# Experts' up projection in one f32 product, a reordered attention front, and a later fill of the value tile

## The diff under test

The weight and activation splits go; the up projection of each expert is one f32 product. In the attention front q and k are projected first, softplus runs ahead of the phases, the mean of its square is kept once per head and token (64 numbers per partition for each of q and k), and its inverse root is spread back over the channels by GpSimd and TensorE and multiplied into the amplitude. The sign bit is set by an integer operation in place of two f32 operations. The fill of the value tile waits until the rows of the first expert stage are normalised.

```diff
-                    if b and 1 <= slot < 5:
-                        splits.round(act, slot - 1)
...
-                if n == J - 2:
-                    splits.low(pool, 0)
...
-                if n < 3:
-                    splits.low(pool, n + 1)
...
# attention, TensorE
             def mean(s):
                 pe.wait_ge(square_ready, s + 1)
-                mm(ps_mean[s], consts[:, MEAN:MEAN + P], soft[:, s, :], start=True, stop=True).then_inc(mean_done, 1)
+                for t in range(TC):
+                    last = mm(ps_mean[s][:, t * H:(t + 1) * H], soft[:, s, t * P:(t + 1) * P], head_means, start=True, stop=True)
+                last.then_inc(mean_done, 1)
+
+            def spread_inverse(s):
+                pe.wait_ge(expanded, s + 1)
+                for t in range(TC):
+                    last = mm(ps_mean[s][:, t * P:(t + 1) * P], of_channel[:, s, t * P:(t + 1) * P], ident[:], start=True,
+                              stop=True)
+                last.then_inc(inverse_spread, 1)
...
+            def project_angles(s):
+                at = (W_QP, W_KP)[s]
+                mm(ps_a[:, s, :], w[:, at:at + P], xT[:], start=True, stop=True).then_inc(phase_done, 1)
...
-            keep_busy(nc, ps_b[:, 3, :], quiet, 6)
+            keep_busy(nc, ps_a[:, 3, :], quiet, 4)
+            mean(Q)
+            project_angles(Q)
+            mean(K)
+            project_angles(K)
             pe.wait_ge(linear_kept, 2)
             place(K, LIN, (0, 1))
...
+            spread_inverse(Q)
+            spread_inverse(K)
...
+            pe.wait_ge(weights_ready, 2)
             place(K, LIN, (2, 3))
+            place(Q, SIN)
             place(Q, COS)
-            place(Q, SIN)
+            place(K, SIN)
             place(K, COS)
-            place(K, SIN)
# attention, ScalarE
+            for s in range(2):
+                exp_of_size(s)
+            for s in range(2):
+                act.wait_ge(softplus_ready, s + 1)
+                fn(linear[:, s, :], ps_b[:, s, :], ACT.Copy).then_inc(linear_kept, 1)
+            act.wait_ge(mean_done, 2)
+            fn(inverse[:], ps_b[:, 2:4, 0:TC * H], ACT.Ln, bias=col[:, EPS]).then_inc(log_mean_done, 1)
+            act.wait_ge(log_mean_done, 1)
+            fn(inverse[:], inverse[:], ACT.Exp, scale=-0.5).then_inc(inverse_done, 1)
+            nc.scalar.preload_act_table_set("silu_and_others")
             ... (tanh, sine and cosine of the phases follow)
-            for s in range(2):
-                act.wait_ge(mean_done, s + 1)
-                fn(phase[:, s, :], ps_mean[s], ACT.Ln, bias=col[:, EPS]).then_inc(log_mean_done, 1)
-                act.wait_ge(log_mean_done, s + 1)
-                fn(phase[:, s, :], phase[:, s, :], ACT.Exp, scale=-0.5).then_inc(inverse_done, 1)
# attention, GpSimd
+            for s in range(2):
+                pool.wait_ge(inverse_done, 1)
+                nc.gpsimd.tensor_copy(of_channel[:, s, :].rearrange("p (n d) -> p n d", d=HD),
+                                      inverse[:, s, :].unsqueeze(2).broadcast_to([P, TC * H, HD])).then_inc(expanded, 1)
# attention, VectorE
+            v.wait_ge(inverse_spread, 1)
+            stt(amp[:, Q, :], amp[:, Q, :], col[:, LAMBDA], ps_mean[Q], ALU.mult, ALU.mult).then_inc(weights_ready, 1)
+            v.wait_ge(inverse_spread, 2)
+            tt(amp[:, K, :], amp[:, K, :], ps_mean[K], ALU.mult).then_inc(weights_ready, 1)
             for s in range(2):
-                v.wait_ge(inverse_done, s + 1)
-                for n in (COS, SIN):
-                    v.wait_ge(weighed, 2 * s + n)
-                    tt(features[:, s, n, :], features[:, s, n, :], phase[:, s, :], ALU.mult).then_inc(circle_ready, 1)
+                v.wait_ge(weights_ready, s + 1)
+                for one, done in ((sine, sine_done), (cosine, cosine_done)):
+                    v.wait_ge(done, s + 1)
+                    tt(one[:, s, :], one[:, s, :], amp[:, s, :], ALU.mult).then_inc(circle_ready, 1)
# experts
                 for k in range(HC):
-                    mm(ps_h[e % 2][:, k, :], experts.w1_high[:, part(k)], x_high[:], start=True, stop=False)
-                    mm(ps_h[e % 2][:, k, :], experts.w1_low[:, part(k)], x_high[:], start=False, stop=False)
-                for k in range(HC):
-                    last = mm(ps_h[e % 2][:, k, :], experts.w1_high[:, part(k)], x_low[:], start=False, stop=True)
+                    last = mm(ps_h[e % 2][:, k, :], w1[:, part(k)], xT[:], start=True, stop=True)
                 last.then_inc(up_done, 1)
...
             def _(pool):
+                pool.wait_ge(norm.normed, norm.number * norm.NORMED + TC)
                 stacks.fill(pool)
...
-            if half_ahead:
-                take_low(0)
             v.wait_ge(kept, 2)
             norm.scale(v, 1)
-            if not half_ahead:
-                take_low(0)
-            take_low(1)
...
-            moe_phase(nc, block, "moe0", rows, splits, norms[1], kept, (4, 1), half_ahead=True, following=norms[2],
+            moe_phase(nc, block, "moe0", rows, experts, norms[1], kept, (4, 2), half_ahead=True, following=norms[2],
```

More of the change, by code:

```diff
@@ L13 @@
 BF16 = mybir.dt.bfloat16
+I32 = mybir.dt.int32
 AX_X = mybir.AxisListType.X
@@ L270, in scale, with rwkv_phase @@
                                          ALU.subtract, ALU.mult).then_inc(self.normed, 1)
-def rwkv_phase(nc, block, rows, loads, sums, norm, following, splits, first, rest):
+def rwkv_phase(nc, block, rows, loads, sums, norm, following, first, rest):
     x, ident, quiet = rows.x, rows.ident, rows.quiet
@@ L952, in attention_phase @@
         MEAN, SPREAD, MASK = 0, P, 4 * P
-        LAMBDA_RAW, MINUS_ROW, LAMBDA, ONE, EPS, QUARTER, TANH_LAMBDA = (slice(n, n + 1) for n in range(7))
+        LAMBDA_RAW, MINUS_ROW, LAMBDA, ONE, EPS, QUARTER, TANH_LAMBDA, SIGN = (slice(n, n + 1) for n in range(8))
         v_ones = stacks.v_ones
@@ L966, in attention_phase @@
         o_norm = norm.xn[:].rearrange("p (t c) -> p t c", t=TC)
+        inverse, of_channel = sb("inverse", [P, 2, TC * H]), sb("of_channel", [P, 2, T])
+        head_means = consts[:, MEAN:MEAN + P].rearrange("p (h d) -> p h d", d=HD)[:, :, 0]
         probs = sb("probs", [P, BUFFERS, GH, PT])
@@ L987, in attention_phase @@
         exp_of_size_done, log_done, softplus_ready = sem("exp_of_size_done"), sem("log_done"), sem("softplus_ready")
-        square_ready, mean_done, log_mean_done, inverse_done = sem("square_ready"), sem("mean_done"), sem("log_mean_done"), sem("inverse_done")
-        weighed, circle_ready = sem("weighed"), sem("circle_ready")
+        square_ready, mean_done, inverse_done, inverse_spread = sem("square_ready"), sem("mean_done"), sem("inverse_done"), sem("inverse_spread")
+        weights_ready, circle_ready = sem("weights_ready"), sem("circle_ready")
         placed, kept_by_act, kept_by_dve = sem("placed"), sem("kept_by_act"), sem("kept_by_dve")
         scored, maxima_taken = sem("scored"), sem("maxima_taken")
+        log_mean_done, expanded = sem("log_mean_done"), sem("expanded")
         cleared, maxima_turned, with_max_ready = sem("cleared"), sem("maxima_turned"), sem("with_max_ready")
@@ L1013, in place @@
                 if n != LIN:
-                    pe.wait_ge(circle_ready, 2 * s + n)
+                    pe.wait_ge(circle_ready, 2 * s + (1 if n == SIN else 2))
                 for g in groups:
@@ L1017, in place @@
                     last = mm(placed_in[s][:, g, :], consts[part, SPREAD + n * P:SPREAD + (n + 1) * P], features[part, s, n, :],
-                              start=(n == LIN), stop=(n == SIN))
-                    if n == SIN:
+                              start=(n == LIN), stop=(n == COS))
+                    if n == COS:
                         last.then_inc(placed, 1)
@@ L1176, in _ @@
                 cols = slice(half * HT, (half + 1) * HT)
-                for s, at in enumerate((W_QP, W_KP)):
-                    last = mm(ps_a[:, s, cols], w[:, at:at + P], xT[:, cols], start=True, stop=True)
+                for s, at in enumerate((W_Q, W_K)):
+                    last = mm(ps_b[:, s, cols], w[:, at:at + P], xT[:, cols], start=True, stop=True)
                     if half:
-                        last.then_inc(phase_done, 1)
-            for s, at in enumerate((W_Q, W_K)):
-                mm(ps_b[:, s, :], w[:, at:at + P], xT[:], start=True, stop=True).then_inc(linear_done, 1)
+                        last.then_inc(linear_done, 1)
+            keep_busy(nc, ps_a[:, 3, :], quiet, 3)
             for t in range(TC):
@@ L1185, in _ @@
             last.then_inc(v_done, 1)
-            keep_busy(nc, ps_b[:, 3, :], quiet, 6)
+            keep_busy(nc, ps_a[:, 3, :], quiet, 4)
[3 more added lines that the diff above has]
+            project_angles(K)
             pe.wait_ge(linear_kept, 2)
             place(K, LIN, (0, 1))
-            pe.wait_ge(exp_of_size_done, 1)
-            keep_busy(nc, ps_b[:, 3, :], quiet, 3)
```

(91 more changed lines are left out.)

## The computation

```
x = x + rwkv(layernorm(x))           # 16 heads of 8, scan over 512 tokens
x = x + experts(layernorm(x))        # 8 experts, top 2 of the router
x = x + attention(layernorm(x))
x = x + experts(layernorm(x))

attention:
  q, k, v = x@Wq, x@Wk, x@Wv
  amp(t)  = softplus(t) / sqrt(mean over the head's 8 channels of softplus(t)**2 + 1e-6)
  phi     = pi * tanh(x @ Wqp),  and the same with Wkp for k
  scores  = (q.k + lam*(amp(q)cos(phi_q).amp(k)cos(phi_k) + amp(q)sin(phi_q).amp(k)sin(phi_k))) / sqrt(8)
  causal softmax, times v, times Wo
experts:
  out = sum over e of gate[e] * (gelu(x @ w1[e].T) @ w2[e].T)      # 128 -> 256 -> 128
```

## Baseline

| what | value |
|---|---|
| time before, median of 3 | 186.65 us (186.26 to 186.71) |
| profiled execution, its own time | 186.8 us |
| its span on core 7, the slowest | 185.1 us |
| core 4: span, mean granted clock | 181.4 us, 1.000 |
| core 7: span, mean granted clock | 185.1 us, 0.981 |
| TensorE busy | 171.1 us, 92% |
| VectorE busy | 110.8 us, 60% |
| ScalarE busy | 78.0 us, 42% |
| GpSimd busy | 37.7 us, 20% |

### Its profile

One profiled execution on the slowest core, in us unless ns is written; L12 is line 12 of the kernel. 1 busy time (PEld: TensorE's weight loads), 2 busy tenths in 40 slices (PEclk: granted clock), 3 DMA queues, 4 the chain that ended last, 5 costly groups with the idle time before them and its releaser, 6 DMA issues. The chain is left out here.

```text
span 185.1 us, 3042 instructions; the slowest of 8 cores (181.4 to 185.1 us)
## 1 busy us (share of the span) xinstructions
PE 171.1 (92%) x1170; PEld 110.5 (60%) x1170; DVE 110.8 (60%) x293; ACT 78.0 (42%) x124; POOL 37.7 (20%) x59
## 2 busy tenths in 40 slices
PE   7889999999699999999989969898889988999994
PEld 2346545567388898956334434444443455899994
DVE  2647998985651424486787897778731047634244
ACT  2125266436234242417975006464735734532320
POOL 0210578941500000051100001323141403000000
PEclk9999999999956999999999999999999999999999
DMA  3999400000000000000000000000000000000001
GB/s 76 213 320 328 150 0 4 0 0 0 0 4 0 0 2 4 2 2 0 0 0 4 0 0 4 0 0 4 0 0 5 0 4 0 0 0 4 0 0 57
DMA packets 2750, 5.48 MB, mean 30 GB/s; under 512 B 816, under 2 KB 1712, under 8 KB 2480
## 3 DMA queue, kind: packets, MB, share of 16 engines
q1 hardware_dynamic: 2736, 5.29, 9.7%
HBM read 5.02 MB, written 0.26 MB: 29 GB/s over the span
## 5 line engine op out<-in xcount | busy, mean ns | idle before, releaser
L1707 DVE SCALAR_TENSOR_TENSOR x_rows<-moe_ps_y,moe_gate,x_rows 128x128 f32<-128x128 f32 x58 | 16.3, 344 | 27.2 <-PE moe_ps_y L1596 27.2
L1252 ACT ACTIVATE attn_probs<-attn_ps_b 128x1024 f32<-128x1024 f32 (+1 forms) x24 | 20.7, 881 | 25.2 <-PE attn_ps_b L1076 25.2
L1596 PEld LDWEIGHTS moe_ps_y<-experts_in_w,moe_hidden 128*128 128x128 f32 x232 | 28.2, 194 | 1.1
L1596 PE MATMUL moe_ps_y<-experts_in_w,moe_hidden 128*128 128x128 f32 x232 | 28.1, 277 | 0.0
L1634 ACT ACTIVATE moe_hidden<-moe_ps_h 128x1024 f32<-128x1024 f32 x16 | 16.3, 1023 | 24.5 <-PE moe_ps_h L1565 24.1
L1354 DVE TENSOR_REDUCE attn_maxima<-attn_ps_a 128x2 f32<-128x768 f32 (+6 forms) x23 | 21.3, 945 | 6.1 <-PE attn_ps_a L1065 5.7
L1076 PE MATMUL attn_ps_b<-attn_with_max,attn_keys 32*128 32x512 f32 (+3 forms) x128 | 20.2, 467 | 1.3 <-ACT attn_probs L1252 1.3
L1331 POOL TENSOR_SCALAR_AFFINE_SELECT attn_probs<-attn_probs 128x512 f32<-128x512 f32 x16 | 10.0, 635 | 47.2 <-ACT attn_probs L1252 47.2
L1065 PE MATMUL attn_ps_a<-attn_keys,attn_queries 32*128 32x512 f32 (+3 forms) x104 | 18.1, 480 | 0.8 <-DVE attn_with_max L1360 0.8
L1562 PE MATMUL moe_ps_h<-moe_x_high,experts_w_high 128*128 128x512 f32 x28 | 13.0, 465 | 0.0
L724 POOL TENSOR_TENSOR rwkv_rs<-rwkv_recept,rwkv_state 128x256 f32<-128x256 f32 x15 | 10.3, 693 | 10.7 <-DVE rwkv_state L809 10.7
(11 more groups left out here) (258 smaller groups left out, 298.5 us busy)
## 6 DMA issues: line engine op xcount, KB each, us to landing
experts_in_w<-in_w SPq DMA_DIRECT2D x2, 1024.0 KB, 11.4
sums_in_centred<-in_centred_sums SPq DMA_DIRECT2D x1, 512.0 KB, 7.8
mixing_in_w<-in_rwkv_weights SPq DMA_DIRECT2D x1, 416.0 KB, 6.3
attention_in_w<-in_attn_weights SPq DMA_DIRECT2D x1, 384.0 KB, 12.5
mixing_in_w<-in_rwkv_weights SPq DMA_DIRECT2D x1, 320.0 KB, 4.9
attention_in_consts<-in_attn_consts SPq DMA_DIRECT2D x1, 320.0 KB, 12.1
x_rows<-in_x SPq DMA_DIRECT2D x2, 128.0 KB, 2.7
mixing_in_spread<-in_selections SPq DMA_DIRECT2D x1, 256.0 KB, 7.3
```

The source lines that it names most:

```text
L1252: fn(probs[:, g % BUFFERS, 2 * pair:2 * pair + 2, at:at + width], banks(("scores", n))[:, :, 0:width], ACT.Exp, scale=SCALE).then_inc(exp_ ...
L1596: last = mm(output_of(e, t), hidden[:, e % DEEP, of_hidden], w2[:, (e * HC + k) * C:(e * HC + k + 1) * C], start=(k == 0), stop=(k == HC - 1))
L1707: stt(x[:, cols], output_of(e, t), gate[:, e, t:t + 1], x[:, cols], ALU.mult, ALU.add).then_inc(added, 1)
```

## A guess before measuring

TensorE was taken to bound both expert stages. Terms of +3.6, -0.2 (splitting work removed), -1.2 and -1.4 us summed to +0.8 us; full clock where some 3 us were lost gave about 184.6 us, range 182.6 to 188.0.

## Timing with the edit

The edit cost 3.7% of the run time.

The changed kernel took 192.38 us (median, 192.28 to 194.45) against 186.65 us. The ratio is 1.037, interval 1.027 to 1.048. The changed kernel is slower by 5.7 us, outside the forecast range of 182.6 to 188.0 us.

What follows compares the result with a forecast made beforehand.

Steps and rivals of the forecast that it cites:

- The f32 product: Both expert stages: an up block needs 1.72 us instead of 1.47, +3.6 us in all, all on the path.
- The late fill: First expert stage: two VectorE scalings no longer run beside GpSimd's memset, TensorE's 1.31 us idle goes; -1.2 us.
- The attention front: Normalising 64 numbers removes four multiplications and wide logarithm and exponential, but puts sines behind softplus and a table load; -1.4 us.
- I get the last cosine product at about 97 and scores 1.4 us earlier: Attention front: end time from adding durations up, where the normalising multiplications ran to 98.05 us before; -1.4 us.
- The clock: First expert stage: with the idle time gone, full clock from 51 to 60 us, where the drop lost some 3 us.
- the way to slower: Clock drop stays or moves into the attention front's new waits, on a single core: 188 us; slower overall given 0.25.

## Looking back

### Why the prediction was wrong

It forecast 184.6 us, a gain, and the kernel took 192.38 us. The main cause of the loss is the single f32 product in the experts' up projection. The same change without that part takes 182.93 us, 3.8 us faster than the kernel before. Two things make up the 9.4 us between it and the changed kernel: about 4.6 us that the product costs at full clock, and for the rest, some 4.8 us, lower clock in stretches that the kernel with split products runs at full clock.

Against the forecast the time is 7.8 us too long. By the runs, 1.0 us of that is the product's cost, 2.0 us the attention front, and the remaining 4.8 us drops of the clock, in the new front above all, which the sum had at nothing.

- **The f32 product, forecast +3.6 us: right in kind, too small.** TensorE bounds the expert stages. The forecast set 1.72 us for an up block of two full f32 products, which came true, against 1.47 us for the six rounded products before (0.245 each), read from the start of the up block to the start of the down block. This 1.47 us is the term that was wrong: the first rounded product's start stands some 0.08 us early in the trace, the products follow each other after some 0.23 us, and six cost 1.39 us. So each expert costs 0.33 instead of 0.25 us more, and the two stages together became 4.6 instead of 3.5 us longer on cores at full clock. A full f32 product of the same 512 columns takes 0.86 us. The Trainium skill, page "FP8 and Floating Point Precision", section TensorE Precision Notes, says that true FP32 takes four passes through the array; the trace agrees, with 0.86 against 0.23 us for a rounded product, 3.7 times as long. Three rounded products (0.69 us) are cheaper than one full one.
- **The late fill, forecast -1.2 us and the drop of the clock in the first expert stage gone: right.** With that line alone the kernel took 182.31 us, 4.4 us less than before; the two scalings fell from 1.80 to 0.60 us, TensorE's wait of 1.31 us vanished, and the clock stayed full from 50 to 60 us, where it had dropped. The Trainium skill, "GPSIMD Engine Reference", section 1 Specifications, lists GpSimd's SBUF interfaces as shared with VectorE, with contention for VectorE instructions that run in a two-port mode or read two inputs from SBUF. The trace agrees in that the same scalings took 1.80 us beside the memset and 0.60 us without it; in which mode they run it does not show.
- **The attention front, forecast -1.4 us: wrong in sign.** At full clock it is 0.6 us longer (19.31 against 18.75 us on undropped cores; 182.93 against 182.31 us with and without it beside the late fill). The failing step is "I get the last cosine product at about 97 and scores 1.4 us earlier"; against the 98.05 us of before, 97 is also only some 1.1 us earlier. The prediction names the sines behind the softplus chain and a table load, and none of VectorE's work that now waits for that load. In the trace VectorE sets the end: behind the table load it has two sign operations, the weighting of both amplitudes and four products, eight operations without a gap from 90.31 to 94.94 us. Four normalising multiplications were removed, yet the last product ended 16.66 us after the start of the first transpose, where it took 16.19 us before and the forecast amounts to 15.1.
- **The clock, forecast to be full: right for the first expert stage, wrong for the kernel.** The forecast sum goes to 184.6 us by full clock throughout; that step failed. The prediction named, as the way to slower, a drop that moves into the new front's waits on a single core, at 188 us. It moved there, but on seven of eight cores of the profiled execution, and it came on top of a sum that was 3.0 us too low already. The drop cost 3.2 us in the front on one core (22.53 against 19.31 us) and 4.9 us on the slowest (24.18 us). Two of the eight cores had a second drop: the slowest also fell to 0.63 from 12 to 16 us, in the RWKV stage, after waits of which one, of 1.22 us, was for a transfer of weights, and another to 0.57 from 112 to 116 us. With TensorE's wait of 0.88 us for the square of the softplus, ahead of the first mean, filled with four more short products of zeros, nothing else changed, the front kept full clock on all eight cores of the profiled execution, and the kernel took 189.28 us instead of 192.38.

One after another the runs part the change so (each figure is the difference of two measured times, so the sum closes of itself): 186.73 us before, less 4.4 for the late fill (182.31), plus 0.6 for the new front (182.93), plus 6.4 for f32 products with the wait filled (189.28), plus 3.1 for the unfilled wait (192.38). Of the 6.4 us about 4.6 are longer products; the rest fits a shorter drop on one or two cores, behind two later waits of 0.76 and 0.78 us for the maxima ahead of the softmax: with the drop the profiled execution's slowest core took 187.6 us, the next one 185.9.

What stays open: why the same wait of 0.88 us drops the clock on most cores behind f32 products and on none behind split products. That f32 products are needed is refuted: with split products and a wait of 1.74 us 21 of 24 cores dropped. Length alone does not settle it either: f32 products beside the early fill had a wait of 1.14 us in the first expert stage and no drop. And the later waits of 0.76 and 0.78 us, the same in all these kernels, were followed by a drop on one of eight cores of the kernel before, on three of eight with f32 products, late fill and the old front, and on none of 32 with f32 products, early fill and the old front.

### What to carry to other kernels

Price a product by the start-to-start time of its own format and not by the number of instructions: here three rounded products of 512 columns took 0.69 us back to back and one f32 product 0.86 us. When a front is reordered, add up each engine's work behind the last thing that all of it waits for (here a table load); the end cannot come before the longest of these sums, whichever operations went away. After any change in a kernel whose TensorE waits, read the granted clock of every core: a wait of about a microsecond that is filled with cheap products was worth 3 to 5 us in two kernels here, and the slowest of eight cores sets the time.

### What was not expected of the hardware

- The kernel before loses more to one memset on GpSimd than the memset lasts: 1.8 us of memset beside two scalings cost 4.4 us of time, through TensorE's wait and the drop of its clock behind it (186.73 against 182.31 us).
- The clock drops with a delay and not on all cores alike. In the changed kernel the wait ended at 86.15 us on core 7 and the clock fell at about 89 us; core 6, with the same wait of 0.88 us, kept full clock.
- Four filler products of zeros, about a microsecond together (recorded 1.03 us), decide over 5.2 us: 182.93 us with them, 188.17 us without, in the kernel with split products.
- Where TensorE goes from 128-column f32 products to 512-column rounded ones, the first rounded product stands some 0.08 us early in the trace. Read from block to block, six rounded products seem to take 1.47 us; read from product to product they take 1.39. Behind the same 128-column products the first full f32 product shows no such shift (1.78 us for sixteen down products, 0.11 us each).
